# Quantising the weights of a fused gated cross-attention and FP4 feed-forward kernel: the division by block scales moves from GpSimd to VectorE, and the lead-in steps get an order of their own

### What does this kernel compute?

```python
def fp4_quant_dequant(x):                      # blocks of 16 along the last dim
    xb = x.reshape(shape[:-1] + (shape[-1] // BLOCK, BLOCK))
    scale = jnp.maximum(jnp.max(jnp.abs(xb), axis=-1, keepdims=True) / 6.0, 1e-12)
    xn = xb / scale
    q = _GRID[jnp.searchsorted(_MID, jnp.abs(xn))] * jnp.sign(xn) * scale
    return q.reshape(shape)

def fp4_linear(x, w):                          # both sides quantised
    return jnp.einsum('bsk,nk->bsn', fp4_quant_dequant(x), fp4_quant_dequant(w))

q, k, v = heads(ln(x) @ wq + bq), heads(ctx @ wk + bk), heads(ctx @ wv + bv)   # 16 heads of 32
attn = softmax(q @ k.T / sqrt(32) + (1 - mask) * -1e9) * group_prob
x = x + tanh(g_xattn) * ((attn @ v) @ wo + bo)
y = ln(x)
x = x + tanh(g_ffn) * fp4_linear(silu(fp4_linear(y, w_gate)) * fp4_linear(y, w_up), w_down)
```

### Which lines change?

GpSimd keeps the division of the first two rows of `w_down`. VectorE divides the other two and the eleven pairs itself (`value`), right behind the rounding of the job two before. A pair is divided in two halves of 512 values a partition. The maxima of gate and up and the inverse scales are taken in the load phase, ahead of the steps, so 16 jobs are left, four to a step. The staged projection weights are loaded and split in the order q, k, v, o instead of v, o, q, k, and the waits for them name one weight each. Steps -4 to -1 get their own order on each engine. The order of the later steps is also another: on TensorE `scores(2)` and `scores(3)` now both come ahead of `down(0)`, and `rows_t()` ahead of `f1(5)`; on ScalarE `exps(3)` comes earlier; on VectorE `inverse(0)` and `inverse(1)` come earlier, `mult(5)` ahead of `maxima(3)`; on GpSimd `softmax(0)` comes first.

```diff
         GT = 2 * IT
         GB, DB = GT * XB, KT * HB
         flat_p = pT[:, :, :].rearrange("p h r -> p (h r)")
-        g_scale, g_tmp1 = flat_p[:, 0:GB], flat_p[:, H * P // 2:H * P // 2 + GB]
+        g_scale, g_inv0 = flat_p[:, 0:GB], flat_p[:, GB:2 * GB]
...
-        SLOTS = 5
-        J_MAX, J_PAIR = KT, KT + 5
+        SLOTS = 4
+        J_PAIR = KT + 1
...
-        staged = [("v", wv, flat["x"]), ("o", wo, flat["a"]), ("q", wq, se[:, 0, :]), ("k", wk, se[:, 1, :])]
+        staged = [("q", wq, flat["x"]), ("k", wk, flat["a"]), ("v", wv, se[:, 0, :]), ("o", wo, se[:, 1, :])]
...
-                side(); loads(); store(); keys(); queries(); hidden_t(); quantised_t()
+                if T.begun():
+                    side(); loads(); store(); keys(); queries(); hidden_t(); quantised_t()
+                else:
+                    keys(); hidden_t(); side(); store(); queries(); loads(); quantised_t()
...
-            def over(k, dst, src, inv):
-
-                if k >= 2:
-                    po.wait_ge(wz_step, 4 * k - 6)
-                pool.tensor_tensor(dst, src, inv, ALU.mult).then_inc(wv_ok, 1)
...
             def down(r):
-                over(r, h[:, r % 2, :].rearrange("p (j b) -> p j b", j=BLOCK),
-                     wd32[:, r, :].rearrange("p (b j) -> p j b", j=BLOCK),
-                     d_inv[:, r * HB:(r + 1) * HB].unsqueeze(1).to_broadcast([P, BLOCK, HB]))
-
-            def pair(g):
-
-                over(KT + g, g_v[g % 2].rearrange("p (t j b) -> p t j b", t=2, j=BLOCK),
-                     wgu32(2 * g, 2).rearrange("p (t b j) -> p t j b", t=2, j=BLOCK),
-                     g_inv[:, 2 * g * XB:(2 * g + 2) * XB].rearrange("p (t b) -> p t b", t=2).unsqueeze(2)
-                     .to_broadcast([P, 2, BLOCK, XB]))
+                pool.tensor_tensor(h[:, r, :].rearrange("p (j b) -> p j b", j=BLOCK),
+                                   wd32[:, r, :].rearrange("p (b j) -> p j b", j=BLOCK),
+                                   d_inv[:, r * HB:(r + 1) * HB].unsqueeze(1).to_broadcast([P, BLOCK, HB]), ALU.mult)\
+                    .then_inc(wv_ok, 1)
...
@@ -551,9 +543,11 @@
             all_max(4, 0, 4)
             low(0)
             all_max(5, 6, 7)
+            low(1)
             po.wait_ge(inv_ok, 1)
             down(0); down(1)
-            low(1); low(2); low(3)
+            low(2); low(3)
...
-
-                def weights(slot):
-
-                    n = job_of(T, slot)
-                    if 0 <= n < KT - 2:
-                        down(n + 2)
-                    elif n == J_PAIR - 2:
-                        all_max(6, 4, 6)
-                    elif n == J_PAIR - 1:
-                        po.wait_ge(inv_ok, 2)
-                        po.wait_ge(w_lo, 2)
-                        pair(0)
-                        po.wait_ge(inv_ok, 3)
-                        pair(1)
-                    elif J_PAIR <= n < J_PAIR + ITEMS - 2:
-                        pair(n - J_PAIR + 2)
...
-                weights(0); queries_low(); mask_term(); softmax(0); weights(1); weights(2); weights(3); norm2()
-                norm1(); weights(4); softmax(1); softmax(2); keys_values_low(); softmax(3)
+                if T.begun():
+                    softmax(0); queries_low(); mask_term(); softmax(1); norm2(); norm1(); softmax(2)
+                    softmax(3); keys_values_low()
+                else:
+                    mask_term(); queries_low(); norm1(); softmax(0); norm2(); keys_values_low(); softmax(1)
+                    softmax(2); softmax(3)
...
-                ac.wait_ge(wv_ok, k + 1)
+                if k < 2:
+                    ac.wait_ge(wv_ok, k + 1)
+                else:
+                    ac.wait_ge(wd_ok, k - 1)
...
-                exps(0); prob_out(0); prob_out(1); exps(1); prob_out(2); prob_out(3); hidden_magnitude()
-                queries(); weights(0); weights(1); attention_hi(); silu(0); weights(2); silu(1); silu(2)
-                silu(3); exps(2); weights(3); row_magnitude(); silu(4); rows_hi(); silu(5); context_hi()
-                weights(4); exps(3); keys()
+                if T.begun():
+                    exps(0); prob_out(0); prob_out(1); exps(1); prob_out(2); prob_out(3); hidden_magnitude()
+                    queries(); attention_hi(); weights(0); silu(0); silu(1); silu(2); silu(3); exps(2)
+                    weights(1); weights(2); exps(3); weights(3); row_magnitude(); rows_hi(); silu(4); silu(5)
+                    context_hi(); keys()
+                else:
+                    silu(0); exps(0); queries(); prob_out(0); weights(0); silu(1); silu(2); exps(1); silu(3)
+                    hidden_magnitude(); prob_out(1); prob_out(2); exps(2); weights(1); prob_out(3); weights(2)
+                    attention_hi(); rows_hi(); silu(4); context_hi(); exps(3); silu(5); keys(); weights(3)
+                    row_magnitude()
...
+
+            def pair_maxima(c):
+                n = CH[c] * BLOCK // P * 2
+                ve.wait_ge(gu_in[c], 16 * n)
+                block_max(g_scale[:, c * 4 * XB:(c * 4 + n) * XB], wgu32(4 * c, n))
+
+            pair_maxima(0); pair_maxima(1)
             ve.wait_ge(w_all, 2)
...
+            whole = 4 * XB * FULL
+
+            for c in range(2, NCH):
+                pair_maxima(c)
+            done(vec.tensor_reduce(wmx[:, 0:2], g_scale[:, 0:whole].rearrange("p (c g x) -> p g c x", g=2, c=FULL),
+                                   AX.XY, ALU.max))
+            done(vec.tensor_reduce(wmx[:, 2:4], g_scale[:, whole:].rearrange("p (g x) -> p g x", g=2),
+                                   AX.X, ALU.max))
+            vec.tensor_tensor(wmp[:, 4:6], wmx[:, 0:2], wmx[:, 2:4], ALU.max).then_inc(w_max, 1)
+            ve.wait_ge(w_max, 6)
+            done(vec.tensor_scalar(g_scale, g_scale, 1.0 / 6.0, 1e-12, ALU.mult, ALU.max))
+            done(vec.reciprocal(g_inv0, g_scale))
+
+            def value(k):
+
+                if k >= KT + 2:
+                    ve.wait_ge(wz_step, 4 * (k - 2) + 2)
+                elif k < KT:
+                    ve.wait_ge(wz_step, 4 * (k - 2) + 2)
+                elif k == KT:
+                    ve.wait_ge(w_lo, 2)
+                else:
+                    ve.wait_ge(wz_step, 4 * KT)
+                if k < KT:
+                    dst, src = h[:, k % 2, :].rearrange("p (j b) -> p j b", j=BLOCK), \
+                        wd32[:, k, :].rearrange("p (b j) -> p j b", j=BLOCK)
+                    inv = d_inv[:, k * HB:(k + 1) * HB].unsqueeze(1).to_broadcast([P, BLOCK, HB])
+                    vec.tensor_tensor(dst, src, inv, ALU.mult).then_inc(wd_ok, 1)
+                else:
+                    g = k - KT
+                    for t in range(2):
+                        i = 2 * g + t
+                        last = vec.tensor_tensor(
+                            g_v[g % 2][:, t * D:(t + 1) * D].rearrange("p (j b) -> p j b", j=BLOCK),
+                            wgu32(i, 1).rearrange("p (b j) -> p j b", j=BLOCK),
+                            g_inv[:, i * XB:(i + 1) * XB].unsqueeze(1).to_broadcast([P, BLOCK, XB]), ALU.mult)
+                    last.then_inc(wd_ok, 1)
...
-            def pair_inverses():
+            def pair_parts():
 
                 ve.wait_ge(wz_step, 4 * KT)
-                done(vec.tensor_reduce(wmx[:, 0:2], g_scale[:, 0:whole].rearrange("p (c g x) -> p g c x", g=2, c=FULL),
-                                       AX.XY, ALU.max))
...
-                ve.wait_ge(w_max, 6)
-                inverses(g_scale, g_inv)
-
-            def pair_parts():
-
+                done(vec.tensor_scalar(g_inv, g_inv0, TIE, None, ALU.mult))
+                value(KT)
                 ve.wait_ge(w_all, 3)
                 factor(4, 6, True)
...
-                    elif n == J_PAIR - 2:
-                        pair_inverses()
-                    elif n == J_PAIR - 1:
+                        if n + 2 < KT:
+                            value(n + 2)
+                    elif n == KT:
                         pair_parts()
+                        value(KT + 1)
                     elif n >= 0:
                         pair(n - J_PAIR)
+                        if n - J_PAIR + 2 < ITEMS:
+                            value(KT + n - J_PAIR + 2)
...
-                hidden_scales(); output(); weights(0); h_values(); weights(1); weights(2); h_parts()
-                h_rounding(); inverse(0); attention_low(); inverse(1); h_to_grid(); mult(0); rows_in(); mult(1)
-                middle(); middle_norm(); weights(3); weights(4); h_products(); mult(2); rows_normal()
-                normal2(); row_scales(); mult(3); x_values(); maxima(0); maxima(1); x_parts(); x_rounding()
-                rows_low(); x_to_grid(); mult(4); values_f32(); context_low(); x_products(); maxima(2)
-                inverse(2); maxima(3); mult(5); inverse(3)
+                if T.begun():
+                    hidden_scales(); output(); h_values(); inverse(0); h_parts(); h_rounding(); inverse(1)
```

(83 more changed lines are left out.)

### What does the profiler show before the change?

How to read it: one execution, slowest core, us unless ns; L and a number is a source line. 1 busy time by engine, 2 the same in 40 slices (tenths; PEclk the granted TensorE clock), 3 DMA queues, 4 the chain that set the end, 5 groups by cost and what they waited for, 6 DMA issues and landing times.

```text
span 2339.4 us, 47993 instructions
## 1 busy us (share of the span) xinstructions
PE 2121.5 (91%) x16200; PEld 1255.6 (54%) x16200; DVE 2079.9 (89%) x5458; ACT 1440.0 (62%) x3668; POOL 1082.8 (46%) x877
## 2 busy tenths in 40 slices
PE   0325999999999999999999999999999999999996
PEld 0324556555565555565555555565655555565542
DVE  5977789999999999999999999999999899899994
ACT  2335657666676666666666666675666666666640
POOL 2455544545445554455544545445444445445420
PEclk9956999999999999999999999999999999999998
DMA  7010323323233333333333433333333323333321
GB/s 249 10 21 10 55 59 73 73 59 79 57 77 68 67 72 64 71 71 67 68 68 65 80 56 72 65 71 69 63 74 61 77 57 64 70 71 64 62 46 41
DMA packets 438789, 155.88 MB, mean 67 GB/s; under 512 B 414608, under 2 KB 414608, under 8 KB 438544
## 3 DMA queue, kind: packets, MB, share of 16 engines
q1 hardware_dynamic: 438544, 152.82, 31.5%
HBM read 41.95 MB, written 16.78 MB: 25 GB/s over the span
## 4 chain that ended last, share of the span: by engine, by line
PE 81%; DVE 8%; SPq 4%; issue 3%; ACT 1%; DMA 1%; POOL 1%; DVEq 0%; POOLq 0%; ACTq 0%
PE ps_f L1170 12%; PE ps_f L1172 12%; PE ps_f L1171 12%; PE ps_d L1170 8%; PE ps_d L1171 8%; PE ps_d L1172 8%; PE ps_a L1266 2%; PE ps_p L1170 2%; PE ps_p L1172 2%; PE ps_p L1171 2%; PE ps_s L1244 2%; PE ps_s L1284 2%; PE ps_t L1244 2%; SPq L502 2%; SPq L488 2%
## 5 line engine op out<-in xcount | busy, mean ns | idle before, releaser
L1170 PE MATMUL ps_f<-WGU,xqT 128*128 128x512 f16 (+1 forms) x1536 | 556.2, 362 | 3.6 <-DVE h L1000 3.6
L1172 PE MATMUL ps_f<-WGU,xqT 128*128 128x512 f16 (+1 forms) x1536 | 555.6, 362 | 0.0
L1171 PE MATMUL ps_f<-WGU,xqT 128*128 128x512 f16 (+1 forms) x1536 | 555.5, 362 | 0.0
L594 POOL TENSOR_TENSOR se<-se,rden 128x480 f32<-128x480 f32 x256 | 283.4, 1107 | 383.8 <-DVE rden L1048 355.9
L715 ACT ACTIVATE sg<-ps_f,un 128x256 f32<-128x256 f32 (+1 forms) x384 | 173.0, 456 | 438.3 <-PE ps_f L1172 434.6
L736 ACT ACTIVATE se<-se,nmax 128x120 f32<-128x120 f32 x1024 | 389.8, 384 | 1.5
L627 POOL TENSOR_TENSOR qlo<-p,qhi 128x512 f16<-128x512 f32 x64 | 75.0, 1172 | 524.2 <-ACT qhi L784 524.2
L590 POOL TENSOR_TENSOR se<-se,gp 128x480 f32<-128x480 f32 x256 | 310.8, 1214 | 7.8 <-ACT se L736 7.8
L1170 PE MATMUL ps_d<-WD,ha 128*128 128x512 f16 x704 | 269.1, 382 | 36.3 <-issue 20.6
L1171 PE MATMUL ps_d<-WD,ha 128*128 128x512 f16 x704 | 268.9, 382 | 0.0
L1172 PE MATMUL ps_d<-WD,ha 128*128 128x512 f16 x704 | 268.6, 382 | 0.0
(11 more groups left out here) (181 smaller groups left out, 4912.2 us busy)
## 6 DMA issues: line engine op xcount, KB each, us to landing
xin<-in_x SPq DMA_DIRECT2D x64, 256.0 KB, 2.8
qs<-qhi SPq DMA_DIRECT2D x512, 32.0 KB, 1.9
out_rows<-x SPq DMA_DIRECT2D x64, 256.0 KB, 2.5
qs<-qlo SPq DMA_DIRECT2D x256, 32.0 KB, 1.9
cx<-in_ctx SPq DMA_DIRECT2D x16, 240.0 KB, 3.4
mraw<-in_mask_BxSxS_ik SPq DMA_DIRECT2D x64, 60.0 KB, 1.8
gp<-in_fside_BxSxS SPq DMA_DIRECT2D x64, 60.0 KB, 2.0
ks<-khi SPq DMA_DIRECT2D x128, 30.0 KB, 1.9
```

The lines of the kernel that those rows point to most:

```text
L594: pool.tensor_tensor(e, e, rden[:, r, 4 * u:4 * u + 4].unsqueeze(2) .to_broadcast([P, 4, SK]), ALU.mult).then_inc(pr_ok, 1)
L1170: mm(out_, a[0], b[0], start=first, stop=False)
L1171: mm(out_, a[0], b[1], start=False, stop=False)
L1172: return mm(out_, a[1], b[0], start=False, stop=last)
```

### How long did it take before?

| what | value |
|---|---|
| time, median of three runs | 2334.26 us |
| profiled execution: its own time, its span | 2341.24 us, 2339.4 us |
| busy over the span: PE, DVE, ACT, POOL | 2121.5 (91%), 2079.9 (89%), 1440.0 (62%), 1082.8 (46%) us |
| 1300 to 2250 us: PE, DVE, ACT, POOL busy of 950 us | 933.44, 870.49, 623.27, 451.23 us |
| 210 to 240 us: PE, DVE, ACT, POOL busy of 30 us | 15.77, 20.93, 16.49, 14.84 us |
| last gate and up weight rows transposed (L1195) | at 228.5 to 230.1 us |

### What was expected?

TensorE was taken to bound the steady steps, leaving the lead-in to shorten: 36 - 11 - 15 - 19 = -9 us, with finer waits about -11 us, giving 2323 us, range 2302 to 2345 us.

### What happened to the run time?

The kernel now needs 1.1% less time.

| what | before | changed |
|---|---|---|
| time, median of four runs | 2335.36 us | 2309.24 us (2302.2 to 2316.98) |
| ratio of the times | 1 | 0.9889 (95% interval 0.987 to 0.9908) |
| profiled execution: its time, its span | 2341.24, 2339.4 us | 2313.13, 2311.3 us |
| first matmul of the gate and up products | 240.85 us | 218.72 us |
| first output tile combined on VectorE | 302.93 us | 279.11 us |

The account below looks back on a forecast made before the run.

Parts of the forecast that it names:

- TensorE bounds the steady steps and the change acts in the lead-in: Steady steps: TensorE is busy 994.65 of 1000 us, so the change can hardly win there; it can shorten the lead-in.
- the divisions add 36 us to VectorE: Lead-in, VectorE: eleven pairs' divisions make 29 us, two rows of 1408 some 7 more, 36 us added.
- undisturbed operations give back about 15 us: Lead-in, VectorE: without GpSimd's divisions, four operations a pair shorten over eleven pairs, giving back about 15 us.
- the maxima, moved to the load phase, are worth their own 11 us: The five large maxima leave the steps for the load phase, where VectorE idles: 11 us removed.
- about half of 38 us of idle time in the lead-in steps goes: Lead-in, VectorE: without the round trip to GpSimd and with its own order, 19 of about 38 us idle go.
- the 9 us forecast for the lead-in: Sum of the lead-in terms: 36 - 11 - 15 - 19 = -9 us.
- the finer waits: Waits for the projections: they add a little to the gain, taking -9 us to about -11 us.
- scores 3 right behind scores 2 could stall TensorE: Steady steps, strongest way to the other side: 0.4 us stall in each of 64 steps costs 26 us, ending at 2349 us.

### Why was the prediction right in direction and too small?

**Main cause.** The gain of 26 us lies in the lead-in, ahead of the first output tile, which is combined at 279.1 instead of 302.9 us. Up to there VectorE is busy as long as before (229.4 and 227.9 us) and idle 49.7 instead of 75.0 us. Two parts of the change carry this. With the divisions put back on GpSimd the kernel took 2319.6 us instead of 2309.2, 10 us more; with the maxima of gate and up put back into the steps it took 2321.3 us, 12 us more. With the old order of the lead-in steps it took 2313.8 us, 4.6 us more, which its interval can't tell from nothing. With all three undone it took 2336.8 us, 28 us more, about the sum of the three.

**That TensorE bounds the steady steps and the change acts in the lead-in: right.** TensorE is busy 994.65 and 993.81 of 1000 us from 300 to 1300 us, before and after. With the old steady order put back, the time was 2309.4 us, the same.

**That the divisions add 36 us to VectorE: too high.** They added 27.4 us. A half pair took 1.0 to 1.1 us; I had taken the 1.31 us of a similar operation on the activations. That was the mean of two (1.50 and 1.13 us), and beside both of them GpSimd was at work; the shortest of the 64 in the same trace takes 1.03 us.

**That undisturbed operations give back about 15 us: this is the step that failed.** The forecast held that VectorE's operations become shorter when GpSimd no longer divides, which was right: the last product of a pair went from 1381 to 692 ns, and the four rounding operations of all pairs from 58.1 to 44.3 us, 13.8 us less. But I summed over the eleven pairs only. The four rows of `w_down` fell from 40.5 to 20.2 us, another 20.3 us, so that 34.1 us came back. Their last product took 2700 ns in the kernel before and 892 ns after; the trace of the kernel before has this group, and it was left out of the sum. The rows profit twice: GpSimd no longer divides rows 2 and 3, and because the maxima now come first, the rows start at 72.6 us, when GpSimd's splits of the projections are over (they end at 67.6 us). With the divisions alone back on GpSimd the rows took 27.2 us; with the maxima alone back in the steps they began at 56.4 us, beside those splits, and took 29.7 us.

**That the maxima, moved to the load phase, are worth their own 11 us: right in size, partly by luck.** Undoing this part cost 12 us, but not in the way I had summed. The maxima and what belongs to them took 18.3 us in the steps, and 6.1 us came back because the rows of `w_down` began earlier. The first output came 12.7 us later, of which 9.4 us is VectorE's idle time (59.1 instead of 49.7 us) and 3.4 us its busy time. Against the kernel before, VectorE's idle time in the first 60 us fell by only 4.9 us (25.4 to 20.5).

**That about half of 38 us of idle time in the lead-in steps goes: right.** From 60 us to the first gate and up product it fell from 37.0 to 18.6 us. With the 11 us above the forecast has 30 us of idle time go; up to the first output 25.3 us went (75.0 to 49.7).

**What the sum lacked.** On the busy side the forecast has +36 - 15 = +21 us; measured was +1.5 us, of which +27.4 and -34.1 are the two terms above and +8.2 other operations, some of them now beside GpSimd (the scaling of 704 values takes 4.35 us where it took 0.53). The 19.5 us between +21 and +1.5, less the 4.7 us by which the idle term was too large, make the 14.8 us between the 9 us forecast for the lead-in (2 more were added for the finer waits) and the 23.8 us measured there. The largest single piece is the 20.3 us of the rows of `w_down`, the next the 8.6 us by which the divisions were priced too high.

**That scores 3 right behind scores 2 could stall TensorE: it did not.** In the changed kernel TensorE waits 0.4 us in all for VectorE ahead of the scores from 300 to 2200 us.

**Why GpSimd's help was no help.** With the divisions on GpSimd, VectorE was busy 229.4 us up to the first output, with the divisions on VectorE also 229.4 us, although it then does 27.4 us more work. The rounding operations make up the difference: they took 27.5 us longer with GpSimd dividing (20.5 us in the pairs, 7.0 us in the rows of `w_down`). Unused multiplications put on GpSimd, for which nobody waited, made VectorE's busy time 30.8 us longer and the kernel 30 us slower. So the operations disturbed each other by about what was moved. The 12.2 us by which the first output comes later with GpSimd dividing are idle time of VectorE (61.9 instead of 49.7 us), part of it waits for the handing over; which part was not separated further.

### What carries over to other kernels?

Before work is moved between VectorE and GpSimd, compare the durations of the same operation of VectorE within one trace: where they differ by a factor of two to five (0.69 and 3.22 us, 0.89 and 4.64 us here), look what GpSimd ran just then, and sum the excess over all groups of the stretch, not only over those that the change names. Before a duration is borrowed to price a new operation, take the shortest of its group and not the mean of two. Work that fills a wait for transfers is worth putting early; what it is worth also depends on what it delays, here rows of weights that thereby began after the other engine's heavy operations. Undo parts one at a time and then all at once: that the sum of the parts comes near the whole, as here, is what makes the single numbers trustworthy.

### What did the runs show of the hardware?

One product of VectorE in the kernel before, beside a division on GpSimd:

```profile
145.30 3.35 POOL L530 TENSOR_TENSOR h<-WGU,h 128x1024 f32<-128x1024 f32 x1 [3.05 <-DVE hh L873]
145.98 3.22 DVE L878 TENSOR_TENSOR hh<-hh,h 128x1024 f16<-128x1024 f16 x1
```

The product takes 0.69 us alone and 3.22 us here; it ends at 149.20 us, 0.55 us after GpSimd's operation (148.65 us). That is what a wait until the other is done, and a run behind it, would look like, and not a slowing in proportion. It goes the other way too: in the run with the maxima in the steps, GpSimd's split of `Wv` at 60.30 us took 5.45 us beside a VectorE operation that had begun at 60.20, and 4.07 us in the changed kernel. The Trainium skill, page "SBUF — State Buffer", section "Who interferes with whom", describes this as an exclusive lock: an instruction of VectorE with two inputs in SBUF and one of GpSimd that reads SBUF shut each other out for the whole instruction. The trace agrees, with those numbers.

The reductions of the maxima kept their time, whatever GpSimd did. The five large ones took 2.28 us on average in the load phase of the changed kernel, and the one at 49.51 us took 2.29 us though GpSimd split and divided from 46.2 to 57.9 us; in the kernel before they took 2.28 us too, most of them while GpSimd had nothing to do.

```profile
L833 DVE TENSOR_REDUCE pT<-WGU 128x128 f32<-128x2048 f32 x5 | 11.4, 2284 | 7.1 <-DMA WGU<-in_L_ffn_w_up 7.0
```

The same section of the Trainium skill says that a reduction never contends with GpSimd on this chip. The trace agrees: 2.29 us beside GpSimd's work and 2.28 us without it. But not all of the early block is reductions. Two other operations of it stand beside GpSimd's splits and became longer, the first from 0.16 us in the kernel before, the second from 0.53 us (the changed kernel):

```profile
59.48 4.07 POOL L540 TENSOR_TENSOR Wv<-se,Wv 128x2048 f16<-128x2048 f32 x1 [1.61 <-ACT se L673]
...
61.23 2.34 DVE L923 TENSOR_TENSOR wmp<-wmx 128x2 f32<-128x2 f32 x1
...
63.51 4.05 POOL L540 TENSOR_TENSOR Wo<-se,Wo 128x2048 f16<-128x2048 f32 x1
63.60 4.35 DVE L925 TENSOR_SCALAR pT<-pT 128x704 f32<-128x704 f32 x1
```
